# The first loads of every stage issued in the stage in front of it, through a shared region of on-chip memory

## The chip, the cores and the metric

The kernel runs on one core of one Trainium2 chip. A core has a matrix engine (TensorE, PE in the rows), a vector engine (VectorE, DVE), an activation engine (ScalarE, ACT), a general engine (GpSimd, POOL) and an engine that mostly issues DMAs (SyncE, SP; the issuing itself stands in the rows as SPq). Its 16 DMA engines carry data between the chip's main memory and SBUF, the on-chip memory of 128 partitions. The metric is the device time of one execution in microseconds, lower is better.

## The reference, cut to what matters

The input is 2 images of 32 x 32 positions with 512 channels. Three blocks follow one another:

```
x = conv_block(x)                       # windowed attention, then an MLP
t = tokens(x)                           # 2 x 1024 rows of 512
t = t + attention(layernorm(t))         # 16 heads of 32, rotary positions, all 1024 keys
t = t + mixture(layernorm(t))           # 32 experts, 4 per row, and a shared one

# conv_block: 14 x 14 windows of the padded image (9 windows per image)
qkv = xf @ qkv_w + qkv_b + xf @ lora_a @ lora_b * 2
attn = softmax(q*scale @ k.T + rel_h + rel_w)       # 16 heads of 32
x = shortcut + unpartition((attn @ v) @ proj_w + proj_b)
x = x + gelu(layernorm(x) @ mlp_w1 + mlp_b1) @ mlp_w2 + mlp_b2

# mixture: the 4 best of 32 experts among the 4 best of 8 groups, capacity 320 rows
shared = silu(xf @ sg) * (xf @ su) @ sd
out_e  = silu(buf @ wg) * (buf @ wu) @ wd
```

## The kernel before

The program is five stages, A to E, each a block of its own for all engines. A block ends when all of its engines, and the transfers that they wait for, are done; only then does the next begin, and its first instruction on SyncE is its first load. What one stage leaves for the next goes through main memory.

**A, `window_qkv` (line 42).** Rows are normalised, turned and multiplied into q, k and v; the relative terms r of the windows are computed too. For each image SyncE stores, in a loop in hardware (`Fori`, line 198), twelve "units": four of q, four of r, four of k (line 201), and behind each unit of r the value rows of two tiles as 16 small DMAs (line 162). Values leave through two buffers `a_v`, which VectorE refills in line 388 when their stores have landed. The stage waits at its end for the last stores of k.

**B, `window_attention` (line 546).** 16 steps of two heads; a step's operands stand in one of 4 slots (q and k in three stacks A, B and C, and v: 20 loads from scratch memory, and 3 of a constant `pick`). SyncE issues the loads of all four slots (lines 643 to 648), then line 659, a semaphore increment that lets GpSimd write its first output (line 857), then per step the loads four steps on and the store of the output (line 656). The first matrix products are the score maxima of line 690.

**C, `proj_mlp_qkv` (line 1269).** Four chunks of 512 rows: projection (line 1586 fills two PSUM buffers in turn), MLP, normalisation, q, k and v. SyncE loads the projection's weights, the chunk's `oT` and `xin`, and then 11 MB of other weights. GpSimd adds the bias to `xin` (line 1399) when that and two small constants, the bias row and `c_ident`, which ScalarE's queue loads (line 1441), are there; VectorE's line 1530 takes each projection tile with that `xin`, so that the third tile needs the first one taken.

**D, `whole_attention` (line 929).** 16 steps of two heads, 4 slots of three loads each (lines 1003 to 1005); a loop in hardware runs all but the last body of 4 steps. Line 1046 fills the score maxima. SyncE also clears the experts' buffer `xbuf` and stores the output.

**E, `route`, `experts`, `combine` (lines 1659, 2026, 2371).** SyncE loads `w_out`, the two images' attention outputs, the residual rows T1 and the shared expert's weights (lines 1736 to 1744); TensorE starts with the output projection (line 1954). The 32 experts follow, their weights streamed through two sets of tiles `wg`, `wu`, `wd`.

Of the kernel before, what the change touches and what calls it, by code (L numbers as in the profile page):

```python
# [5 lines left out]
F32 = mybir.dt.float32  # L6
BF16 = mybir.dt.bfloat16
# [6 lines left out]
P = 128  # L14
D = 512
# [26 lines left out]
def window_qkv(nc, t, scr):  # L42
# [16 lines left out]
    with ExitStack() as ctx:  # L59
# [9 lines left out]
        X = sb("a_x", [P, TILES, D])  # L69
# [81 lines left out]
        V_STORES = 2 * TPB  # L151

# [15 lines left out]
        with nc.Block() as block:  # L168
            @block.sync
            def _(sp):  # L170
# [375 lines left out]
def window_attention(nc, t, scr, G):  # L546
# [25 lines left out]
    with ExitStack() as ctx:  # L572
# [9 lines left out]
        QQ = [{x: sb(f"q{x}{s}", [P, 2, G.tokens], BF16) for x in G.stacks} for s in range(SLOTS)]  # L582
        KK = [{x: sb(f"k{x}{s}", [P, 2, G.key_cols], BF16) for x in G.stacks} for s in range(SLOTS)]
        Q, K = ([[{x: both[x][:, a, :] for x in G.stacks} for a in range(2)] for both in tiles] for tiles in (QQ, KK))
        VV = [sb(f"v{s}", [P, G.chunks, 2 * HD]) for s in range(SLOTS)]
# [13 lines left out]
        loaded = [sem(f"loaded{s}") for s in range(SLOTS)]  # L599
# [9 lines left out]
        pick_in = [sem(f"pick_in{p}") for p in range(SLOTS)]  # L609
# [319 lines left out]
def whole_attention(nc, t, scr, spent):  # L929
# [14 lines left out]
    with ExitStack() as ctx:  # L944
# [6 lines left out]
        Q, K = ([sb(f"{n}{i}", [P, TOK]) for i in range(SLOTS // 2)] for n in "qk")  # L951
        maxQ = [sb(f"maxQ{i}", [P, TOK], BF16) for i in range(SLOTS // 2)]
        V = [sb(f"v{s}", [P, KT, ROWS]) for s in range(SLOTS)]
# [6 lines left out]
        weighed, sums, out = ([sb(f"{n}{i}", [P, BANK]) for i in range(2)] for n in ("weighed", "sums", "out"))  # L960
# [6 lines left out]
        loaded = [sem(f"loaded{s}") for s in range(SLOTS)]  # L967
# [26 lines left out]
        with nc.Block() as block:  # L994
            @block.sync
            def _(sp):
# [272 lines left out]
def proj_mlp_qkv(nc, t, scr):  # L1269
# [11 lines left out]
    with ExitStack() as ctx:  # L1281
# [6 lines left out]
        PW = sb("proj_w", [P, DC, D])  # L1288
# [12 lines left out]
        oT = sb("oT", [P, DC, CHUNK])  # L1301
        xin, x1, x2, Z = (sb(n, [P, T, D]) for n in ("xin", "x1", "x2", "z"))
# [12 lines left out]
        w_in = [sem(f"w_in{i}") for i in range(3 + W1_LOADS)]  # L1315
        rows_in, rows_turned, columns_ready = sem("rows_in"), sem("rows_turned"), sem("columns_ready")
        first_in, consts_in, consts_set = sem("first_in"), sem("consts_in"), sem("consts_set")
        x_in, o_in, table_in = sem("x_in"), sem("o_in"), sem("table_in")
# [26 lines left out]
        with nc.Block() as block:  # L1345
            @block.sync
            def _(sp):
# [17 lines left out]
                def body(ck, more):  # L1365
                    if more:
                        sp.wait_ge(a_taken, proj_fill(ck, T - 1) + 3)
                        load_chunk(ck + 1)
                    b, hf = image_half(ck)
# [289 lines left out]
def route(nc, ctx, block, t, scr, weights, slot, weight, row_tiles):  # L1659
# [22 lines left out]
    T1 = sb("t1", [P, TILES, D])  # L1682
    Z = [half[:, k, :] for half in (zLow[:].rearrange("p c (a n) -> p (c a) n", n=D), zHigh[:]) for k in range(TILES // 2)]
    zT = sb("zT", [P, DC, N])
    OW = sb("w_out", [P, DC, D])
    hT = sb("hT", [P, HC, BANK])
    oT = [oT0[:], hT[:].rearrange("p (c a) n -> p c (a n)", c=DC)]
    sg, up, dn = ([sb(f"{n}{i}", [P, BANK]) for i in range(2)] for n in ("silu", "up", "down"))
    ident = sb("ident", [P, P])
    cent, cent_n = sb("cent", [NC, D]), sb("cent_n", [NC, 1])  # L1690
    cent_r = sb("cent_r", [NC, 1])
    centT = sb("centT", [P, DC, NC])
# [23 lines left out]
    w_in, o_in, t_in, consts_in = sem("w_in"), [sem(f"o_in{b}") for b in range(IMAGES)], [sem(f"t_in{q}") for q in range(QUARTERS)], sem("consts_in")  # L1716
# [779 lines left out]
```

## Time and profile before

| what | value |
|---|---|
| device time, median of 3 runs | 3858.38 us (3853.59 to 3866.16) |
| time of the profiled execution | 3864.92 us |
| span of the profiled execution | 3863.0 us |
| mean granted TensorE clock | 0.935 of full speed |
| busy share of the span | TensorE 89%, VectorE 30%, ScalarE 25%, GpSimd 10% |
| DMA | 476.17 MB, mean 123 GB/s |
| first load of B, C, D, E on SyncE | 316.9, 744.8, 1501.1, 2167.6 us |

The share of TensorE is a mean over stages with different limits. The page's slices show the seams of the stages as dips: each slice is 96.6 us, and TensorE's tenths are 3 in the fourth (A to B), 7 in the eighth (B to C), 8 in the sixteenth (C to D) and 7 in the twenty-third (D to E), and mostly 9 from the eighth on. The chain of waits runs through TensorE for 34% of the span. What ends TensorE's idle time at each seam stands in the rows below.

### The profile page before, as it was taken

The numbers are of one execution on the slowest core, as the hardware profiler recorded it, in microseconds if no ns is written. First come the engines' busy times: TensorE is split into PE (matmuls) and PEld (weight loads), VectorE is DVE, ScalarE is ACT, GpSimd is POOL, SyncE is SP. The second block draws the span as 40 slices with busy tenths as digits, with TensorE's granted clock in tenths as the row PEclk, the third lists the DMA queues.
The fourth block names the chain that finished last, engine by engine and source line by source line (L and its number), as shares of the span: only waits on it lengthen the run. The fifth ranks groups of instructions, "written<-read, shape, count | busy, mean of one in ns | idle before, by whom it ended". The sixth has DMA issues, their size and how long they took to land. (4 is left out here: it accounts for less than half of the span.)

```text
span 3863.0 us, 48720 instructions
## 1 busy us (share of the span) xinstructions
PE 3442.9 (89%) x17344; PEld 1580.4 (41%) x17345; DVE 1159.0 (30%) x2148; ACT 955.7 (25%) x1970; POOL 402.5 (10%) x417
## 2 busy tenths in 40 slices
PE   6893889799999998999999799999999989989990
PEld 2552777544444443222222254443344434333440
DVE  4544566403030303666666230000000000000004
ACT  2321555411110100555555211111111111111110
POOL 1100111111020101000000013430000000000007
PEclk8997889899999997999999889999999999999995
DMA  4328877321010102021211501115745384666527
GB/s 138 119 85 217 177 165 168 125 87 42 29 71 0 49 11 66 26 76 50 75 50 58 198 0 46 41 61 206 264 174 205 123 315 147 247 255 260 193 92 217
DMA packets 235123, 476.17 MB, mean 123 GB/s; under 512 B 63399, under 2 KB 64087, under 8 KB 234940
## 3 DMA queue, kind: packets, MB, share of 16 engines
q1 hardware_dynamic: 221660, 443.66, 35.2%
q0 software_dynamic: 10240, 26.67, 2.2%
q10 hardware_dynamic: 3040, 3.44, 0.3%
q8 instruction: 111, 1.82, 0.2%
q14 instruction: 72, 0.59, 0.1%
HBM read 364.90 MB, written 118.73 MB: 125 GB/s over the span
## 5 line engine op out<-in xcount | busy, mean ns | idle before, releaser
L1217 DVE TENSOR_REDUCE d_raw<-d_psM 128x1 f32<-128x512 f32 x512 | 329.4, 684 | 209.6 <-PE d_psM L1046 209.4
L1163 ACT ACTIVATE d_p<-d_psS 128x512 f32<-128x512 f32 x512 | 277.9, 594 | 240.7 <-PE d_psS L1070 239.7
L1046 PE MATMUL d_psM<-d_k,d_q 32*128 32x512 f32 x1024 | 314.8, 681 | 12.2 <-DMA d_v<-v 12.2
L2332 DVE TENSOR_TENSOR e_zT<-e_zT,e_psU 128x512 f32<-128x512 f32 x92 | 63.3, 688 | 731.6 <-PE e_psU L2170 439.3
L1082 PE MATMUL d_psO<-d_p,d_v 128*32 128x512 f32 x1024 | 271.6, 609 | 7.9 <-ACT d_sums L1155 4.2
L1082 PE MATMUL d_psO<-d_p,d_ones 128*32 128x512 f32 x1024 | 271.6, 609 | 0.0
L1070 PE MATMUL d_psS<-d_q,d_k 32*128 32x512 f32 x1024 | 271.6, 602 | 0.0
L1607 PE MATMUL c_psM<-c_xnT,c_w 128*128 128x512 f32 x512 | 223.2, 598 | 3.7 <-ACT c_xnT L1457 3.7
L1616 PE MATMUL c_psA<-c_w,c_hT 128*128 128x512 f32 x512 | 220.4, 592 | 0.0
L2170 PE MATMUL e_psG<-wg,e_zT 128*128 128x512 f32 x480 | 219.3, 599 | 0.0
L2219 PE MATMUL e_psA<-wd,e_hT 128*128 128x512 f32 x480 | 217.4, 595 | 0.0
L2170 PE MATMUL e_psU<-wu,e_zT 128*128 128x512 f32 x480 | 215.9, 592 | 0.0
L2284 ACT ACTIVATE e_zT<-e_psG 128x512 f32<-128x512 f32 x92 | 55.0, 597 | 522.2 <-PE e_psG L2170 413.0
L712 PE MATMUL b_psS<-b_qA,b_kA 128*98 128x56 bf16 (+2 forms) x576 | 130.6, 248 | 28.2 <-ACT b_qC L792 11.4
L1553 DVE TENSOR_TENSOR c_x<-c_psA,c_x 128x512 f32<-128x512 f32 x16 | 11.1, 692 | 473.5 <-PE c_psA L1616 473.5
L1607 PEld LDWEIGHTS c_psM<-c_xnT,c_w 128*128 128x128 f32 x512 | 97.9, 192 | 126.9 <-issue 125.8
L1616 PEld LDWEIGHTS c_psA<-c_w,c_hT 128*128 128x128 f32 x512 | 97.3, 190 | 122.5 <-issue 122.5
L887 DVE TENSOR_REDUCE b_negmax<-b_psM 98x2 f32<-98x392 f32 (+2 forms) x224 | 114.6, 518 | 106.7 <-PE b_psM L690 103.8
L2396 POOL DMA_INDIRECT wg<-out_e,slot x24 | 25.0, 1041 | 1147.8 <-DMA out_e<-e_hT 1140.8
L2170 PEld LDWEIGHTS e_psG<-wg,e_zT 128*128 128x128 f32 x480 | 88.4, 190 | 126.1 <-issue 126.1
L904 DVE RECIPROCAL b_sums<-b_sums 64x196 f32<-64x196 f32 (+1 forms) x144 | 120.3, 845 | 58.5 <-ACT b_sums L820 58.5
L2219 PEld LDWEIGHTS e_psA<-wd,e_hT 128*128 128x128 f32 x480 | 88.5, 190 | 109.7 <-issue 98.5
(254 smaller groups left out, 5312.2 us busy)
## 6 DMA issues: line engine op xcount, KB each, us to landing
wg<-L_ffn_wg SPq DMA_DIRECT2D x32, 2048.0 KB, 9.4
wu<-L_ffn_wu SPq DMA_DIRECT2D x32, 2048.0 KB, 11.6
wd<-L_ffn_wd SPq DMA_DIRECT2D x32, 2048.0 KB, 10.9
xbuf<-d_zeros SPq DMA_DIRECT2D x16, 1280.0 KB, 6.8
e_zT<-xbuf SPq DMA_DIRECT2D x33, 512.0 KB, 10.3
out_e<-e_hT SPq DMA_DIRECT2D x32, 512.0 KB, 10.2
b_kA<-k SPq DMA_DIRECT2D x64, 220.5 KB
k<-a_pieces SPq DMA_DIRECT2D x8, 1323.0 KB, 4.8
```

Of the source, the lines that this page charges most:

```text
L712: mm = pe.matmul(psS[a][buf][0:G.key_rows, j * nq:(j + 1) * nq], K[p][a][x][:, G.keys(kb)], Q[p][a][x][:, G.queries(g)], start=(x == "A"), ...
L887: dve.tensor_reduce(negmax[a][0:rows, c:c + m], psM[i % 2][0:rows, 0:m * KEYS].rearrange("p (m k) -> p m k", m=m), AX.X, ALU.max, negate=T ...
L904: done = dve.reciprocal(by, by)
L1046: pe.matmul(psM[bank(p, n)][:], Q[p // 2][r, c * P:(c + 1) * P], K[p // 2][r, h * BANK:(h + 1) * BANK], start=True, stop=True, tile_positi ...
L1070: pe.matmul(psS[bank(p, 2 * i + a)][:], K[p // 2][r, kt * P:(kt + 1) * P], Q[p // 2][r, g * BANK:(g + 1) * BANK], start=False, stop=True, ...
L1082: mm = pe.matmul(psO[at * HD:(at + 1) * HD, :], w, probs[a][i % 2][:], start=(kt == 0), stop=(kt == KT - 1), tile_position=(0, at * HD))
L1163: act.activation(probs[a][i % 2][:], psS[bank(p, n)][:], ACT.Exp).then_inc(exp_done, 1)
L1217: dve.tensor_reduce(raw[:, g, a, c, h:h + 1], psM[bank(p, n)][:], AX.X, ALU.max).then_inc(max_taken, 1)
L1607: mm = pe.matmul(psM[m % 2][:], W1[:, c, m * P:(m + 1) * P], xnT[:, c, :], start=(c == 0), stop=(c == DC - 1))
L1616: mm = pe.matmul(psA[k % 2][:], hT[:, m, k * P:(k + 1) * P], W2[:, m, :], start=(m == 0), stop=(m == MC - 1))
L2170: mm = pe.matmul(ps[(p + u) % 2][:], xT[p][:, d, at:at + P], W[p][:, d, hf * HALF:(hf + 1) * HALF], start=(d == 0), stop=(d == DC - 1))
L2219: mm = pe.matmul(psD[:], hT[(p + u) % 2][:, i, :], WD[p][:, hf * MC + i, :], start=(hf == 0 and i == 0), stop=(hf == 1 and i == MC - 1))
```

## The change

One region of SBUF, 32 KB per partition, is allocated around all stages. It holds A's input rows X first, then B's slot 0, then C's projection weights with `oT`, `xin` and `z`, then the operands of all 4 slots of D with two working tiles, then working tiles of E. Each stage's first loads are issued by SyncE in the stage in front of it, when the region's former content is spent. E's first loads go into tiles of their own (T1, `w_out`) and into the experts' weight tiles, which are allocated ahead of D.

- A: the loop over images becomes Python code, so that every DMA has a constant address. In the second image, slot 0's stack A is loaded ahead of the first k store, stack B ahead of the second, v and the queries of stack C ahead of the third. B then loads only the keys of stack C and its `pick` rows for slot 0.
- B: in the last body, ahead of step 12's output store, C's three first loads.
- C: in the last chunk, after the projection has read the region, D's twelve first loads.
- D: behind the stores of steps 12 to 15, four lots for E.
- E: only the second image's `oT` is left.

Nothing that TensorE, VectorE, ScalarE or GpSimd compute is changed, nor their order.

```diff
-def window_qkv(nc, t, scr):
+def window_qkv(nc, t, scr, region, early):
...
-        X = sb("a_x", [P, TILES, D])
+        X, _ = cut(region, 0, (TILES, D))
...
-                with sp.Fori(0, IMAGES) as it:
+                for it in range(IMAGES):
                     for u, (kind, g) in enumerate(UNITS):
+                        if it == IMAGES - 1 and kind == "k" and g < len(EARLY):
+                            if g == 0:
+                                sp.wait_ge(z_ready, IMAGES * IT)
+                                sp.wait_ge(pads_in, 16 * pads)
+                                for p in range(2):
+                                    sp.wait_ge(stored[p], 16 * (NU // 2 + 1))
+                                    sp.wait_ge(v_stored[p], 16 * V_STORES * (IT // 2 + 1))
+                            early.load(sp, t, scr, EARLY[g])
...
+class FirstSlot:
...
+    def load(self, sp, t, scr, what):
+        if what == "V":
+            keys = scr["v0"][0].rearrange("(c k) d -> k c d", k=self.G.key_rows)[:, :, 0:2 * HD]
+            sp.dma_start(self.v[0:self.G.key_rows], keys).then_inc(self.loaded, 16)
+            what = "C"
+        q_rows, k_rows = self.stacks(scr)[what]
+        for i, (src, piece) in enumerate(q_rows):
+            sp.dma_start(self.q[what][i * HD:(i + 1) * HD, :, :], src[piece, 0:2 * HD, :].rearrange("(a r) n -> r a n", a=2)
+                         ).then_inc(self.loaded, 16)
+        if what == "C":
+            return
...
+class FirstChunk:
+    def load(self, sp, t, scr):
+        sp.dma_start(self.w, t["proj_w"].rearrange("(c p) n -> p c n", p=P)).then_inc(self.w_in, 16)
+        sp.dma_start(self.oT, scr["o0"][0:D, 0:BANK].rearrange("(c p) n -> p c n", p=P)).then_inc(self.o_in, 16)
+        sp.dma_start(self.xin, t["x"][0:BANK, :].rearrange("(k p) d -> p k d", p=P)).then_inc(self.x_in, 16)
...
 # window_attention
                 sp.dma_start(identb[:], t["ident_bf16"]).then_inc(consts_in, 16)
-                for p in range(SLOTS):
+                for i, piece in enumerate(slot0.stacks(scr)[LAST][1]):
+                    sp.dma_start(KK[0][LAST][i * HD:(i + 1) * HD, :, :],
+                                 k3[piece, 0:2 * HD, :].rearrange("(a r) n -> r a n", a=2)).then_inc(loaded[0], 16)
...
+                for p in range(1, SLOTS):
...
                         if more:
                             load(sp, s + SLOTS, p)
+                        elif p == 0:
+                            for i in range(2):
+                                sp.wait_ge(stored[i], 16 * (STEPS // (2 * IMAGES) + 1))
+                            chunk0.load(sp, t, scr)
...
 # proj_mlp_qkv
-                sp.dma_start(PW[:], t["proj_w"].rearrange("(c p) n -> p c n", p=P)).then_inc(w_in[0], 16)
-                load_chunk(0)
...
+                    else:
+                        sp.wait_ge(a_taken, proj_fill(ck, T - 1) + 3)
...
+                        for step in range(FirstSteps.SLOTS):
+                            steps0.load(sp, scr, step)
...
 # whole_attention
-                for p in range(SLOTS):
-                    load(p, p)
...
+                        if not more:
+                            if p == 0:
+                                for i in range(2):
+                                    sp.wait_ge(stored[i], 32 * (STEPS // (2 * IMAGES) + 1))
+                            routing0.load(sp, t, scr, p)
```

SyncE's order, from the last value store to the second k store, stood so before the change (`v0`, `k0`, `q0`, `r0` are the scratch arrays, `a_v` the value buffers, `a_pieces` the unit buffers; the loop's body stands once):

```order
L162 ISA
L162 DMA v0<-a_v1 4x512
L200 REGISTER_ALU
L201 ISA
L201 DMA k0<-a_pieces0 128x3x1764
L200 REGISTER_ALU
L201 ISA
L201 DMA k0<-a_pieces1 128x3x1764
```

The same place after the change, in the second image, where `region` is slot 0 of B:

```order
L180 DMA v0<-a_v1 2x14x512 x4
L180 DMA v0<-a_v1 4x512 x4
L600 DMA region<-q0 32x2x1024 x4
L605 DMA region<-k0 32x2x1764 x4
L227 DMA k0<-a_pieces0 128x3x1764
L600 DMA region<-q0 32x2x1024 x2
L600 DMA region<-r0 32x2x1024 x2
L605 DMA region<-k0 32x2x1764 x2
L609 DMA region<-const_pick 32x2x1764 x2
L227 DMA k0<-a_pieces1 128x3x1764
L596 DMA region<-v0 98x18x64
```

The instructions between two DMAs (ISA, REGISTER_ALU) are gone, and 8 loads and again 8, with 2 of the constant among them, stand ahead of the first two k stores. At the start of B, SyncE's order for slot 0 was this:

```order
L643 DMA b_ident<-const_ident_bf 128x128
L646 DMA b_kB<-const_pick 32x2x1764 x2
L646 DMA b_kC<-const_pick 32x2x1764
L627 DMA b_qA<-q 32x2x1024 x4
L630 DMA b_kA<-k 32x2x1764 x4
L627 DMA b_qB<-q 32x2x1024 x2
L627 DMA b_qB<-r 32x2x1024 x2
L630 DMA b_kB<-k 32x2x1764 x2
L627 DMA b_qC<-q 32x2x1024 x2
L627 DMA b_qC<-r 32x2x1024
L630 DMA b_kC<-k 32x2x1764 x2
L635 DMA b_v<-v 98x18x64
```

And after the change, where slot 1's loads follow the third of these rows:

```order
L787 DMA b_ident<-const_ident_bf 128x128
L789 DMA b_kC<-k 32x2x1764 x2
L791 DMA b_kC<-const_pick 32x2x1764
L795 DMA b_kB<-const_pick 32x2x1764 x2
L795 DMA b_kC<-const_pick 32x2x1764
L771 DMA b_qA<-q 32x2x1024 x4
L774 DMA b_kA<-k 32x2x1764 x4
```

Three loads are left of slot 0, and everything behind them comes 20 loads sooner in the queue. At the seam of D and E, SyncE's order was this before (`xbuf` is cleared from `d_zeros`, `o` takes the attention's output):

```order
L1018 DMA xbuf<-d_zeros 128x5x512
L1021 DMA o<-d_out 64x512 x2
L994 UNCONDITIONAL_BRANCH
L1734 UNCONDITIONAL_BRANCH
L1736 DMA e_w_out<-L_attn_w_out 128x4x512
L1738 DMA wg<-o 128x4x1024
L1740 DMA e_t<-t 128x4x512 x2
L1738 DMA e_hT<-o 128x4x1024
L1740 DMA e_t<-t 128x4x512 x2
L1742 DMA wg<-L_ffn_sg 128x4x1024
L1743 DMA wu<-L_ffn_su 128x4x1024
L1744 DMA wd<-L_ffn_sd 128x8x512
```

After the change, from step 13's output stores on; `w_out` and the first half of `o` stand in the same way behind step 12's stores (the two branches are the end of D and the start of E, `region` is here the second image's `oT`):

```order
L1172 DMA o<-d_out 64x512 x2
L680 DMA early_t<-t 128x4x512 x4
L1169 DMA xbuf<-d_zeros 128x5x512
L1172 DMA o<-d_out 64x512 x2
L684 DMA wg<-L_ffn_sg 128x4x1024
L684 DMA wu<-L_ffn_su 128x4x1024
L1169 DMA xbuf<-d_zeros 128x5x512
L1172 DMA o<-d_out 64x512 x2
L686 DMA wd<-L_ffn_sd 128x8x512
L1147 UNCONDITIONAL_BRANCH
L1900 UNCONDITIONAL_BRANCH
L1902 DMA region<-o 128x4x1024
```

All that the routing needs first stands ahead of the end of D; one load, the second image's `oT`, is behind it.

## Rows read from the trace of the kernel before

**Rows 1.** Waits of TensorE, whole span: line, releaser: total us, times, longest us

```profile
PE b_psM L690 <- DMA b_v<-v: 35.7, 1, 35.7
PE e_psA L1954 <- DMA wg<-o: 25.0, 1, 25.0
...
PE c_psA L1586 <- DMA c_oT<-o: 16.0, 1, 16.0
...
PE a_psV L424 <- DVE a_v L388: 12.5, 5, 3.1
```

**Rows 2.** Timeline of SyncE, image 1 of stage A: start us, us, operation, count

```profile
245.73 10.34 SPq L162 DMA_DIRECT2D v<-a_v  x16
256.25 0.41 SPq L201 DMA_DIRECT2D r<-a_pieces  x1
...
291.38 7.19 SPq L201 DMA_DIRECT2D k<-a_pieces  x2
```

**Rows 3.** Who waited for line 162's value stores: us, times

```profile
  DVE a_v L388: 44.7, 12
```

**Rows 4.** Timelines of SyncE, VectorE and GpSimd at the start of stage B

```profile
318.69 1.84 SPq L627 DMA_DIRECT2D b_qA<-q  x4
...
328.07 8.78 SPq L646 DMA_DIRECT2D b_kB<-const_pick  x2
...
332.43 0.09 DVE L876 MEMSET b_ones<- 128x32 f32 x1
...
386.89 1.41 POOL L857 TENSOR_TENSOR b_out<-b_weighed,b_sums 64x196 f32<-64x196 f32 x3 [88.14 <-SPq L659]
```

**Rows 5.** Windows: us, each engine's busy us, granted clock, DMA share, GB/s

```profile
290.00:318.00 28.00, 13.38 (x32) 5.61 (x30) 17.86 (x21) 8.80 (x14) 6.17 (x3) 0.83 0.51 201
318.80:339.05 20.25, 0.00 (x1) 0.01 (x1) 11.43 (x9) 0.00 (x0) 0.00 (x0) 0.50 1.07 229
```

**Rows 6.** Key stores (page, DMA issues) and line 656's attention stores, to landing

```profile
k<-a_pieces SPq DMA_DIRECT2D x8, 1323.0 KB, 4.8
...
DMA to landing us min/median/max: 2.8/9.2/10.5
```

**Rows 7.** Timelines of SyncE, GpSimd, VectorE, start of C; c_ident's load

```profile
744.84 0.43 SPq L1356 DMA_DIRECT2D c_proj_w<-L_conv_proj_w  x1
...
759.21 4.51 POOL L1399 TENSOR_TENSOR c_xin<-c_xin,c_proj_b 128x2048 f32<-128x2048 f32 x1 [17.71 <-DMA c_xin<-x]
...
773.38 0.69 DVE L1530 TENSOR_TENSOR c_x<-c_psA,c_xin 128x512 f32<-128x512 f32 x1 [2.74 <-PE c_psA L1586]
...
L1441 ACTq DMA_DIRECT2D c_ident<-const_ident x1: 450/450/450, 745.3 to 745.3; - x1
...
DMA to landing us min/median/max: 8.0/8.0/8.0
```

**Rows 8.** Start of D: timelines, clock windows, line 1046's matmuls; line 1217 (page)

```profile
1502.31 0.48 DVE L1207 MEMSET d_zeros<- 128x512 f32 x1
...
1510.16 2.07 PE L1046 MATMUL d_psM<-d_k,d_q 32*128 32x512 f32 x4 [12.16 <-DMA d_v<-v]
...
1502.00:1503.00 1.00, 0.00 (x0) 0.00 (x0) 0.74 (x2) 0.00 (x0) 0.00 (x0) 0.96 0.27 74
1503.00:1504.00 1.00, 0.00 (x0) 0.00 (x0) 0.00 (x0) 0.00 (x0) 0.00 (x0) 0.50 1.01 266
...
L1046 PE MATMUL d_psM<-d_k,d_q x68: 1052/1056/1217, 1510.2 to 1545.5; 32*128 32x512 f32 x68
...
L1046 PE MATMUL d_psM<-d_k,d_q x72: 587/638/692, 1559.9 to 1599.7; 32*128 32x512 f32 x72
...
L1217 DVE TENSOR_REDUCE d_raw<-d_psM 128x1 f32<-128x512 f32 x512 | 329.4, 684 | 209.6 <-PE d_psM L1046 209.4
```

**Rows 9.** Timelines of VectorE and TensorE at the start of E

```profile
2167.85 0.17 DVE L1824 MEMSET e_ones<- 128x128 bf16 x1
...
2180.28 10.17 PE L1954 MATMUL e_psA<-e_w_out,wg 128*128 128x512 f32 x17 [25.02 <-DMA wg<-o]
```

More of the change, by code:

```diff
@@ L39, with cut @@
 BANK = 512
-def window_qkv(nc, t, scr):
+SHARED_TILE = TILES * D
+def cut(region, at, shape, dt=F32):
+    words = 1
+    for n in shape:
+        words *= n
+    words = words // 2 if dt == BF16 else words
+    piece = region[:, at:at + words]
+    if dt != F32:
+        piece = piece.bitcast(dt)
+    if len(shape) == 2:
+        return piece.rearrange("p (a b) -> p a b", b=shape[1]), at + words
+    return piece, at + words
+def window_qkv(nc, t, scr, region, early):
     MT = D // P
@@ new lines, with __init__, load @@
+class FirstSteps:
+    SLOTS = 4
+    def __init__(self, nc, ctx, region):
+        at, self.q, self.k, self.v = 0, [], [], []
+        for _ in range(self.SLOTS // 2):
+            for of in (self.q, self.k):
+                tile, at = cut(region, at, (TOK,))
+                of.append(tile)
+        for _ in range(self.SLOTS):
+            tile, at = cut(region, at, (TOK // P, 2 * HD))
+            self.v.append(tile)
+        self.weighed, self.sums = [], []
+        for of in (self.weighed, self.sums):
+            for _ in range(2):
+                tile, at = cut(region, at, (BANK,))
+                of.append(tile)
+        assert at <= SHARED_TILE
+        self.loaded = [ctx.enter_context(nc.semaphore(f"steps_loaded{s}")) for s in range(self.SLOTS)]
+    def load(self, sp, scr, s):
+        rows, half = slice(s * 2 * HD, (s + 1) * 2 * HD), slice(s % 2 * 2 * HD, (s % 2 + 1) * 2 * HD)
+        sp.dma_start(self.q[s // 2][half, :], scr["q1"][rows, :]).then_inc(self.loaded[s], 16)
+        sp.dma_start(self.k[s // 2][half, :], scr["k1"][rows, :]).then_inc(self.loaded[s], 16)
+        sp.dma_start(self.v[s], scr["v1"][0].rearrange("(c k) d -> k c d", k=P)[:, :, rows]).then_inc(self.loaded[s], 16)
@@ new lines, with __init__, tile, sem @@
+class FirstRouting:
+    def __init__(self, nc, ctx, weights):
+        def tile(name, shape):
+            return ctx.enter_context(nc.sbuf_tensor("early_" + name, shape, F32))
+        def sem(name):
+            return ctx.enter_context(nc.semaphore("early_" + name))
+        self.T1, self.OW = tile("t1", [P, TILES, D]), tile("w_out", [P, DC, D])
+        self.oT0, self.shared = weights[0][0], weights[1]
+        self.w_in, self.o_in, self.shared_in = sem("w_in"), sem("o_in"), sem("shared_in")
+        self.t_in = [sem(f"t_in{q}") for q in range(N // BANK)]
+    def load(self, sp, t, scr, lot):
+        T = BANK // P
+        if lot == 0:
+            sp.dma_start(self.OW[:], t["w_out"].rearrange("(c p) n -> p c n", p=P)).then_inc(self.w_in, 16)
+            sp.dma_start(self.oT0[:], scr["o1"][0:D, :].rearrange("(c p) n -> p c n", p=P)).then_inc(self.o_in, 16)
+        elif lot == 1:
+            for q in range(N // BANK):
+                sp.dma_start(self.T1[:, q * T:(q + 1) * T, :], scr["t0"][q * BANK:(q + 1) * BANK, :]
+                             .rearrange("(k p) d -> p k d", p=P)).then_inc(self.t_in[q], 16)
+        elif lot == 2:
+            for tile, name in zip(self.shared[0:2], ("sg", "su")):
+                sp.dma_start(tile[:], t[name].rearrange("(c p) n -> p c n", p=P)).then_inc(self.shared_in, 16)
+        else:
+            sp.dma_start(self.shared[2][:], t["sd"].rearrange("(c p) n -> p c n", p=P)).then_inc(self.shared_in, 16)
@@ L551, in window_attention @@
+def window_attention(nc, t, scr, G, slot0, chunk0):
     V = G.name
@@ L959, in whole_attention @@
         maxT = [sb(f"maxT{g}", [P, QC, HEADS_PER_STEP, HD], BF16) for g in range(GROUPS_Q)]
-        weighed, sums, out = ([sb(f"{n}{i}", [P, BANK]) for i in range(2)] for n in ("weighed", "sums", "out"))
+        weighed, sums = steps0.weighed, steps0.sums
+        out = [sb(f"out{i}", [P, BANK]) for i in range(2)]
         zeros = sb("zeros", [P, D])
@@ L1656, in _, with route @@
                 body(CHUNKS - 1, False)
-def route(nc, ctx, block, t, scr, weights, slot, weight, row_tiles):
+def route(nc, ctx, block, t, scr, weights, slot, weight, row_tiles, region, early):
     QUARTER = BANK
```

110 lines of the change are left out of this document (72 added, 38 removed).

## The prediction, made before the changed kernel ran

> **What bounds the kernel now.** I read the page first: TensorE is busy for 89% of the span, so the change can only earn what TensorE idles at the seams. The waits of TensorE come next [rows 1]: 35.7 us for slot 0's values at the start of B, 25.0 us for E's first loads, 16.0 us for C's, and 12.5 us in five waits on VectorE's value buffers in A; D's first wait, 12.16 us, is in the timeline [rows 8]. The loads at the four seams start only when the stage in front has ended, so in these waits the chain is "last store, end of stage, first load, first matrix product". What each seam gives is read from its own timeline: which instruction would be late next if the load were already there.
>
> **A, the loop written out.** In the second image a unit of r occupies SyncE from 245.73 to 256.66: 10.34 us for 16 value stores, 0.65 each, then the next unit's store [rows 2]. Loads with constant addresses at the start of B take 1.84/4 = 0.46 us each [rows 4]. So 16 x (0.65 - 0.46) = 3.0 us less per unit, four units per image. The stores' landing bounds this from the other side, since VectorE waited for line 162's stores 12 times, 44.7 us in all [rows 3]; only what reaches TensorE counts, and that is 12.5 us [rows 1]. Ends 0 and 12.5. I take 7, a little over half, because SyncE, issuing without a break, seems to set most of each wait, and landing the rest.
>
> **A, the early loads.** They put 20 DMAs (8, 8 and 4) ahead of the first three k stores, some 9 us of issue at 0.46 us each, which is as long as SyncE would otherwise wait for the next unit. Slot 0 is 4274 KB by the shapes; 3613 KB go early and 661.5 KB (two keys of stack C and a `pick`) stay. Behind them on SyncE stand the k stores, for which ScalarE and VectorE wait with the unit buffers. From 290 to 318 us the DMA engines are half busy (share 0.51, 201 GB/s) [rows 5], which leaves about 14 us of capacity; 3613 KB at the 229 GB/s of B's first slot [rows 5] are 16.2 us. So some 2 us don't fit, and the last store queues behind the third lot's 825 KB, 3.7 us. Ends: 0 if all fits, 16.2 if everything is serial. I take 3.5. The end of A then moves by 7 - 3.5 = 3.5 us to the front.
>
> **B.** GpSimd's first output waits until 386.89 for line 659, which stands behind all 92 loads of the four slots (23 each); it waited 88.14 us [rows 4]. SyncE is there so late because its issue blocks: the two `pick` rows after slot 0's values took 8.78 us [rows 4] with the DMA share at 1.07 [rows 5]. It is bytes, then, that set this time, and 3613 KB fewer are 16.2 us. The maxima themselves can begin when VectorE's memsets are through (332.52 before [rows 4], the same distance from the stage's start after), instead of at 339.05 where window two of [rows 5] ends; but GpSimd's output is later than both, so the start of the maxima earns nothing more. I take 16.2. The ends are 8.8, if only the one blocked stretch of that row goes, and 17.4, if all goes of the 20.4 us from slot 0's first load to 339.05 but the 3.0 us that 661.5 KB need. A to B: 3.5 + 16.2 = 19.7.
>
> **C.** Its three first loads are in the queue in B's last body, where TensorE waits on nothing of theirs. TensorE could start at once, but `xin` needs GpSimd, and GpSimd needs `c_ident`, issued at 745.3 with 8.0 us to land [rows 7]: 753.3 instead of 759.21. Add 4.51 for the bias, 0.69 for VectorE's first tile, and two more fills at 2.74 + 0.69 = 3.43 us (the third and fourth, which wait for the two PSUM buffers): the fourth tile is taken from 765.4 on instead of 773.38 [rows 7], 8.0 us. TensorE's pause between the second and the third fill may bring it back to the half clock (the stretch before B's first maxima has 0.50 [rows 5]), so I take 7. Ends: 4, if `c_ident` lands no sooner and fills three and four run at the half clock; 13.9, if `c_ident` lands at once and four fills follow 745.1 without a gap (13.7 + 0.7 = 759.5).
>
> **D.** The twelve loads come in C's last chunk. TensorE then waits only for the memsets, which end at 1502.31 + 0.48 = 1502.79; it started at 1510.16 [rows 8]. 7.2 us, ends 6.5 and 7.3, at the same half clock: the granted clock fell from 0.96 to 0.50 at 1503 [rows 8], when TensorE had no work, and I expect the fall to come a moment before or after the earlier start.
>
> **E.** The memsets end at 2167.85 + 0.17 = 2168.02; TensorE started at 2180.28 after a wait of 25.02 [rows 9]. 12.2 us, ends 11.5 and 12.3. The second half of `o`, left to E, has the time of the first image's projections. In D the lots stand behind the output stores, and line 656's stores of the like kind land in 2.8 us on a free queue and 9.2 behind loads [rows 6]; GpSimd needs a buffer back two steps later, so that costs nothing. If this cover were gone, the four last outputs would each be late by some 6 us.
>
> **Sum.** 19.7 + 7 + 7.2 + 12.2 = 46.1 us. The profiled execution took 3864.9 (span 3863.0, 1.9 around it): 3818.8. The median of the runs shown is 6.5 lower; 3858.4 - 46.1 = 3812.
>
> **Rivals.**
>
> *The early loads cost A what they save B.* The k stores of 1323 KB land in 4.8 us now [rows 6]; if each queues behind its lot, A ends later by 8 instead of earlier by 3.5, and with B's 16.2 the seam gives 8 instead of 19.7. Line 656's stores speak for it (2.8 against 9.2 us behind loads [rows 6]), the half idle DMA engines speak against it [rows 5]. Time: 3858.4 - 8 - 26.4 = 3824.
> The Trainium skill, "DMA: Bandwidth & Descriptors", section "Queues, rings and completion order", says that on each DMA engine the descriptors of one issuing engine are consumed in ring order. By that rule a k store can't pass the lot issued before it, and this rival would hold wherever a lot isn't through when its store comes; line 656's 9.2 us agree with it.
>
> *D keeps the full clock.* If D's earlier start catches the clock before its fall, the first 68 fills, which took 35.3 us (1510.2 to 1545.5 at 1056 ns), run at 638 ns [rows 8]. VectorE reduces two fills at a time in 684 ns [rows 8], so 34 x 0.684 = 23.3 is the least, 12 us less at best, 10 with the rest of the step: 3802. Against it: TensorE still idles from 1498.0 (1510.16 - 12.16) to about 1502.9, and before, that same stretch ended in the fall at 1503 [rows 8]. For it: the two moments are so close that a small shift decides.
> The Trainium skill, "TensorE: Matmul & The Clock Gate", Part 1, says that the half rate is the default, into which an idle TensorE falls back, and that activity releases it. The row at 1503 agrees with the fall, and so the rule holds this rival's chance down; that fills alone didn't bring the clock back for 35 us stands in the rows of the fills.
>
> *D's low clock lasts longer: slower than before.* D's first 35 us of fills (1510.2 to 1545.5) ran at the half clock before fills of 638 ns came [rows 8]; if the low clock holds for further steps, each of D's 16 steps (666 us, 41.6 each) costs at most another 41.6. Two steps more give 3812 + 83 = 3895, and it decides from 46.1/41.6 = 1.1 steps on. The place is the start of D, where operands that are already there let fills run in a different rhythm. For it: no row shows what ended the low clock. Against it: VectorE's reduces set the same rhythm as before.
>
> *The early loads don't come early.* Each lot stands behind semaphore waits on SyncE. Where these last until the stage's end, nothing moves at the seams, and only A's loop is left: 3858 - 7 = 3851. Against it: all the conditions are those of the image, step or chunk before.
>
> **How the numbers follow.** Forecast 0.62, early loads that cost A 0.18, full clock 0.12, longer low clock 0.03, loads not early 0.05. This kernel's runs differ by about 0.3% (11.6 us). The first three are all faster by more than that: 0.92. The last is within it: 0.05. Slower: 0.03. With every term at its worse end the sum is 0 - 16.2 + 8.8 + 4 + 6.5 + 11.5 = 14.6 us (3844), with every one at its better end 12.5 + 17.4 + 13.9 + 7.3 + 12.3 = 63.4 us (3795). They don't all fall to one side at once, so I take 3797 to 3830: below, the full clock in D and some 5 us more; above, the first rival with B and C half way to their worse ends.
>
> **What would show it.** A: the distance of two r units' value stores falls from about 11.5 us towards 9, the k stores land later than 4.8 us, and B's first DMA comes at about 313. B: GpSimd's first output 54 us after the stage's start, instead of 70. C: GpSimd starts 8.5 us after the stage's start, instead of 14.4. D: TensorE's first fill within 2 us of the stage's start, at 1056 ns. E: TensorE within 1 us. The forecast is wrong if B's first output doesn't move, or if a stage that isn't at a seam becomes longer.

## The result and the profile after

The changed kernel takes 3833.58 us (median of 5 runs, 3832.29 to 3835.76), beside 3860.8 us of the kernel before (5 runs, 3853.59 to 3866.6). The ratio is 0.9929, 95% interval 0.9914 to 0.9944: 27 us less, where 46 were forecast, and above the stated range. The profiled execution took 3832.8 us (span 3830.9), 32.1 us less than the profiled one of before, which lay 4 us above its median.

The stages, cut at the first DMA of each, in the two profiled executions:

| stage | before, us | after, us | difference | forecast |
|---|---|---|---|---|
| A | 316.9 | 323.0 | +6.1 | -3.5 |
| B | 428.0 | 414.7 | -13.3 | -16.2 |
| C | 756.3 | 753.5 | -2.8 | -7 |
| D | 666.6 | 660.5 | -6.0 | -7.2 |
| E | 1695.3 | 1679.2 | -16.1 | -12.2 |

TensorE's waits after (line, releaser; total us, times, longest), which answer to [rows 1]:

```profile
PE b_psM L843 <- DVEq L1031: 38.3, 1, 38.3
...
PE b_psO L883 <- ACT b_sums L973: 16.2, 15, 12.2
...
PE e_psA L2112 <- DVEq L1983: 13.6, 1, 13.6
...
PE a_psV L450 <- DVE a_v L414: 12.8, 5, 3.0
...
PE d_psM L1202 <- DVEq L1365: 5.3, 1, 5.3
...
PE c_psA L1747 <- DVEq L1663: 4.6, 1, 4.6
...
PE c_psA L1747 <- DVE c_x L1691: 4.1, 1, 4.1
```

None of the first waits of B, C, D and E is for a load any more: they end with a semaphore increment of VectorE that stands behind its memsets. C's 16.0 us became 4.6 and 4.1, D's 12.2 became 5.3, E's 25.0 became 13.6. B's first wait didn't shrink (35.7 before, 38.3 now): TensorE's first matrix product of B comes 16.4 us behind B's first DMA instead of 22.2, but its last one of A ends 21.9 us ahead of that DMA instead of 13.5, because A's last stretch became longer. A 12.2 us wait for ScalarE (longest of line 883) stands behind it, as one of 14.0 us did before:

```profile
PE b_psO L730 <- ACT b_sums L820: 18.3, 16, 14.0
```

The waits on `a_v` in A are what they were.

SyncE's timeline at the end of A (start, duration) is where the forecast broke; it answers to [rows 2]:

```profile
253.43 9.32 SPq L180 DMA_DIRECT2D v<-a_v  x16
...
265.05 8.94 SPq L180 DMA_DIRECT2D v<-a_v  x16
...
276.68 8.95 SPq L180 DMA_DIRECT2D v<-a_v  x16
285.87 1.75 SPq L600 DMA_DIRECT2D region<-q  x4
287.67 1.84 SPq L605 DMA_DIRECT2D region<-k  x4
289.55 0.43 SPq L227 DMA_DIRECT2D k<-a_pieces  x1
290.02 1.85 SPq L600 DMA_DIRECT2D region<-q  x2
...
295.98 0.43 SPq L227 DMA_DIRECT2D k<-a_pieces  x1
...
296.97 13.53 SPq L600 DMA_DIRECT2D region<-q  x2
...
311.01 7.02 SPq L227 DMA_DIRECT2D k<-a_pieces  x2
323.01 0.36 SPq L787 DMA_DIRECT2D b_ident<-const_ident_bf  x1
```

The values' units still begin 11.6 us apart (253.43, 265.05, 276.68; 11.3 to 11.6 before), though each takes SyncE 9 us instead of 10.5. The first two k stores are 6.4 us apart as before (6.8), but the third comes 15.0 us later, at 311.01; before, it came 6.5 us behind the second. B's first DMA is at 323.01.

### The profile page after: what moved, and what is told of

It is laid out like the page before. It is cut to its first block and busy times, and to the rows that moved or that the text cites. A ratio compares the mean times of both kernels' runs of the same rounds, so it can differ in the third digit from the quotient of the medians.

```text
span 3830.9 us, 48383 instructions
## 1 busy us (share of the span) xinstructions
PE 3440.1 (90%) x17343; PEld 1581.4 (41%) x17345; DVE 1158.7 (30%) x2148; ACT 955.4 (25%) x1970; POOL 402.5 (11%) x417
## 3 DMA queue, kind: packets, MB, share of 16 engines
q10 hardware_dynamic: 3040, 3.44, 0.3%
## 5 line engine op out<-in xcount | busy, mean ns | idle before, releaser
L1202 PE MATMUL d_psM<-region 32*128 32x512 f32 x1024 | 314.8, 681 | 5.3 <-DVEq L1365 5.3
L1238 PE MATMUL d_psO<-d_p,region 128*32 128x512 f32 x1024 | 271.6, 609 | 7.9 <-ACT region L1311 4.2
L1226 PE MATMUL d_psS<-region 32*128 32x512 f32 x1024 | 271.8, 602 | 0.0
L2377 PE MATMUL e_psA<-wd,region 128*128 128x512 f32 x480 | 217.4, 595 | 0.0
L1714 DVE TENSOR_TENSOR c_x<-c_psA,c_x 128x512 f32<-128x512 f32 x16 | 11.1, 691 | 473.3 <-PE c_psA L1777 473.3
L2377 PEld LDWEIGHTS e_psA<-wd,region 128*128 128x128 f32 x480 | 88.5, 190 | 109.7 <-issue 98.5
L2364 PE MATMUL e_psA<-wd,region 128*64 128x512 f32 x512 | 120.3, 613 | 12.1 <-ACT region L2447 12.1
```

The costliest lines, as they stand in the source:

```text
L1202: pe.matmul(psM[bank(p, n)][:], Q[p // 2][r, c * P:(c + 1) * P], K[p // 2][r, h * BANK:(h + 1) * BANK], start=True, stop=True, tile_positi ...
L1226: pe.matmul(psS[bank(p, 2 * i + a)][:], K[p // 2][r, kt * P:(kt + 1) * P], Q[p // 2][r, g * BANK:(g + 1) * BANK], start=False, stop=True, ...
L1238: mm = pe.matmul(psO[at * HD:(at + 1) * HD, :], w, probs[a][i % 2][:], start=(kt == 0), stop=(kt == KT - 1), tile_position=(0, at * HD))
L2364: mm = pe.matmul(psD[hf * BIG:(hf + 1) * BIG, :], hT[p][:, i, hf * BIG:(hf + 1) * BIG], WD[p][:, hf * MC + i, :], start=(i == 0), stop=(i ...
L2377: mm = pe.matmul(psD[:], hT[(p + u) % 2][:, i, :], WD[p][:, hf * MC + i, :], start=(hf == 0 and i == 0), stop=(hf == 1 and i == MC - 1))
```

## Experiments

The theory after the result: the first two k stores share the DMA engines with 2788 KB of lots, land late, and hold back ScalarE, which has only two unit buffers `a_pieces`; this costs A some 8 us. The written-out loop earns nothing, since the landing of the value stores sets their rhythm. The rivals: SyncE blocked at the value load (13.53 us behind it, above) is the cause; the lots stand ahead of the stores in one queue; the region or the loop delays A in another way. For B, that GpSimd's wait for SyncE's increment is the only thing that the early loads shorten; for C, that two small constants are late because they share the DMA engines with 11 MB of weights.

The stages of every kernel, from its profiled execution (us), with the ratio to the kernel before, measured beside it:

| kernel | A | B | C | D | E | ratio, 95% interval |
|---|---|---|---|---|---|---|
| before | 316.9 | 428.0 | 756.3 | 666.6 | 1695.3 | 1 |
| changed | 323.0 | 414.7 | 753.5 | 660.5 | 1679.2 | 0.9929, 0.9914 to 0.9944 |
| unroll_only | 315.3 | 426.1 | 756.4 | 666.1 | 1693.7 | 1.0, 0.999 to 1.001 |
| no_early_a | 314.4 | 430.1 | 750.4 | 660.5 | 1679.6 | 0.9954, 0.994 to 0.9967 |
| v_late | 325.7 | 422.2 | 752.6 | 660.5 | 1678.3 | 0.9948, 0.9932 to 0.9964 |
| lots_ahead_of_r | 315.1 | 410.6 | 752.7 | 660.4 | 1676.2 | 0.9915, 0.9901 to 0.9928 |
| lots_on_scalar_queue | 320.2 | 415.3 | 750.3 | 660.8 | 1678.6 | 0.9925, 0.9911 to 0.9939 |
| only_a_to_b | 323.5 | 414.1 | 757.1 | 666.5 | 1692.9 | 0.9989, 0.998 to 0.9998 |
| c_consts_first | 323.6 | 411.3 | 746.9 | 660.7 | 1679.3 | 0.991, 0.9895 to 0.9925 |
| credit_first | 323.1 | 400.4 | 753.6 | 660.4 | 1680.0 | 0.9886, 0.987 to 0.9903 |
| before_credit_first | 315.2 | 409.2 | 757.1 | 664.0 | 1695.2 | 0.9961, 0.9947 to 0.9975 |
| lots_early_credit_consts | 315.8 | 396.0 | 746.9 | 660.7 | 1680.0 | 0.984, 0.9826 to 0.9854 |

**The loop alone (unroll_only).**

```diff
-                with sp.Fori(0, IMAGES) as it:
+                for it in range(IMAGES):
```

> The kernel before with stage A's loop over images written out, and nothing else. If SyncE's issue paced the value stores (the prediction): each unit of r is 3 us shorter where TensorE waits, B's first DMA at about 310 instead of 316.9 us, and the time about 7 us below the kernel before (3854 beside 3861). If the landing of the value stores paces A (the theory after the result, since VectorE's 12 waits on them were 45.2 us with shorter issue, 44.7 before): B's first DMA at 315 to 316 us and the time 0 to 2 us below.

The time is that of the kernel before (3862.19 beside 3861.86 us). In its trace, the waits for line 162's stores (us, times) and SyncE's timeline of the second image's value units:

```profile
  DVE a_v L388: 45.1, 12
...
254.40 9.30 SPq L162 DMA_DIRECT2D v<-a_v  x16
...
266.01 8.96 SPq L162 DMA_DIRECT2D v<-a_v  x16
...
277.64 8.95 SPq L162 DMA_DIRECT2D v<-a_v  x16
```

The issue of a unit fell from 10.5 to 9.0 us, the units come 11.6 us apart (11.3 to 11.6 before), and VectorE waits 45.1 us in 12 times beside 44.7 [rows 3]. So it is the landing, through two buffers `a_v`, that sets the rhythm, and the time SyncE saves becomes time SyncE waits. A is 1.5 us shorter in the profile, within what runs differ.

**No early loads in A (no_early_a).**

```diff
-                            early.load(sp, t, scr, EARLY[g])
...
 # window_attention
+                slot0.load(sp, t, scr, "A")
+                slot0.load(sp, t, scr, "B")
+                slot0.load(sp, t, scr, "V")
```

> The changed kernel without the early loads in A: all of slot 0 is loaded at the start of B, in the order of the changed kernel's lots. Theory: the lots cost A about 8 us (its last k stores land late) and give B 14, so without them A ends at about 315 us, GpSimd's first output comes 70 us after B's first DMA, and the time is 5 to 7 us above the changed kernel's 3834. Rival (the lots cost A little, the missing gain went elsewhere): 13 us above or more. Rival (the lots gain nothing net): within 2 us.

A is 8.6 us shorter than in the changed kernel, B 15.4 us longer; the time is 3842.85 us, 0.25% of 3861 or some 10 us above the changed kernel's, by ratios whose intervals overlap slightly. The lots cost A what was expected (8) and give B a little more than expected (14). The time lies between the 5 to 7 us of the theory and the 13 of the rival; it is the stages that side with the theory.

**The third lot in B (v_late).**

```diff
-        EARLY = ("A", "B", "V")
+        EARLY = ("A", "B")
...
 # window_attention
+                slot0.load(sp, t, scr, "V")
```

> The changed kernel with the third lot (slot 0's values, 1764 rows of 256 bytes, and the three queries of stack C) issued at the start of B instead of ahead of the third k store. If the value load is what blocks SyncE (13.5 us at the DMA behind it): the third k store is issued at about 303 instead of 311 us, A ends at about 316, B's first output comes some 4 us later after B's first DMA, the time is 2 to 4 us below the changed kernel's. If it is the sum of the bytes of lots and k stores: the third k store is still late (307 or later), A ends at about 320, the time is the same within 2 us.

This was to tell whether the block of SyncE at the value load makes A longer; it does not. SyncE's third k store, and VectorE's wait in the unit that it carries:

```profile
310.91 0.40 SPq L227 DMA_DIRECT2D k<-a_pieces  x1
...
305.60 2.13 DVE L402 TENSOR_TENSOR a_rest<-a_kv,a_pieces 128x588 f32<-128x588 f32 x3 [7.63 <-ACT a_pieces L317]
```

The first store was at 291.77, so the third is 19.1 us behind it without any value load (21.5 with it, 13.3 in the kernel before), and B's first DMA is 33.9 us behind that first store (33.5 with the value load, 25.5 in the kernel before). A as a whole is 2.7 us longer than in the changed kernel, since its first k store came 2.2 us later; why it did stays open. In the changed kernel VectorE was through with the third unit at 308.6 us, so the 13.53 us block held its store back by 2.4 us at most, and A's end didn't hang on that store but on the fourth unit, which waited for the landing of the second store. B pays for the later lot with 7.5 us. My first reading of the trace, the long block as the cause, was wrong.

**The lots in SyncE's pause (lots_ahead_of_r).**

```diff
-                        if it == IMAGES - 1 and kind == "k" and g < len(EARLY):
+                        if it == IMAGES - 1 and (kind, g) == ("r", 0):
...
+                            for what in EARLY:
+                                early.load(sp, t, scr, what)
```

> The changed kernel with all three lots issued in the second image's pause of SyncE ahead of the first r store (220 to 242 us, where the DMA engines are busy for a tenth), instead of between the k stores. If the lots' place is what delays A's end: k stores at their old distances, A ends at about 314 us instead of 323, B as in the changed kernel (first output 55 us after its first DMA), the time 7 to 9 us below the changed kernel's 3834. If A's end is late for another cause (the region, the written-out loop): the time is within 2 us of it.

SyncE's timeline, and a window of the lots' time (engines' busy us, clock, DMA share, GB/s):

```profile
221.18 2.55 SPq L600 DMA_DIRECT2D region<-q  x4
...
229.87 7.54 SPq L600 DMA_DIRECT2D region<-q  x2
...
289.67 20.49 SPq L227 DMA_DIRECT2D k<-a_pieces  x4
315.14 0.36 SPq L787 DMA_DIRECT2D b_ident<-const_ident_bf  x1
...
220.00:243.00 23.00, 23.00 (x107) 18.94 (x106) 9.30 (x17) 5.42 (x17) 0.00 (x0) 1.00 0.89 195
```

All lots are issued between 221 and 238 us, the DMA engines are at 0.89 there, and TensorE is busy for the whole window. The four k stores then follow as in the kernel before and land in 4.8 us (median; the longest 6.2), A ends at 315.1. B keeps its gain and adds 4 us. The median is 3828.56 us with runs from 3816.91 to 3832.37 (the profiled execution took 3816.91); the intervals of this ratio and the changed kernel's overlap by a little, so the 8 us of A stand in the trace more firmly than in the time.

**The lots in another queue (lots_on_scalar_queue).**

```diff
 # window_qkv, ScalarE, loop over images written out
                         done.then_inc(high_ready, 1)
+                        if it == IMAGES - 1 and kind == "k" and g < len(EARLY):
...
+                            early.load(act, t, scr, EARLY[g])
```

> The changed kernel with the three lots issued by ScalarE, each right behind ScalarE's own part of the k unit in whose front it stood on SyncE, so that lots and k stores stand in two queues; ScalarE's loop is written out for it. ScalarE spends about 3.7 us on issuing per lot. If the k stores land late (11.9 and 14.3 us for the first two, against 4.8) because they stand behind the lots in one queue: they land in 5 to 7 us here, the third k store comes about 14 us behind the first instead of 21.5, and the time is 2 to 6 us below the changed kernel's 3834. If the lots and stores share the DMA engines and the queue doesn't matter: they still land in 9 us or more, the third k store 19 us or more behind the first, the time is the same or some us longer.

The landing of its first and of its second k store:

```profile
DMA to landing us min/median/max: 14.5/14.5/14.5
...
DMA to landing us min/median/max: 11.1/11.1/11.1
```

They are as late as in the changed kernel (11.9 and 14.3), with nothing ahead of them in SyncE's queue but value stores; the page of this run has 7.14 MB in the other hardware queue, q10, instead of 3.44, so the lots did change queues. The third store is 21.8 us behind the first (309.41 to 287.61), and the time is the changed kernel's (ratios 0.9925 and 0.9929). So the order within the queue isn't what delays them: they share something with the lots. That it is the DMA engines fits their share, 1.01 from 287 to 294 us here; the memory behind them, which both use as well, is not told apart from them by any run. The Trainium skill, "DMA: Bandwidth & Descriptors", section "Issuing engines are not separate DMA queues", says that transfers started by different engines run on the same 16 DMA engines and interleave; these two landings agree with it.

**Only the seam of A and B (only_a_to_b).** C's, D's and E's first loads go back to the start of their stages:

```diff
 # proj_mlp_qkv
+                chunk0.load(sp, t, scr)
...
 # whole_attention
+                for step in range(SLOTS):
+                    steps0.load(sp, scr, step)
...
 # route
+        early.load(sp, t, scr, 0)
+        early.load(sp, t, scr, 1)
```

> The changed kernel with the early loads of C, D and E put back to the start of their own stages; only the seam of A and B and the written-out loop are left. Theory: the other three seams gave 3, 6 and 12 to 13 us, so this kernel is 20 to 24 us above the changed kernel's 3834 and 4 to 7 us below the kernel before. Rival (the prediction's terms): 26 us above.

3859.23 us: 0.6% of 3861, 23 us, above the changed kernel by the ratios, and 4 below the kernel before. The three later seams give nearly all of the change. C, D and E are 3.6, 6.0 and 13.7 us longer than in the changed kernel's profile.

**C's constants ahead of its weights (c_consts_first).**

```diff
+                sp.wait_ge(first_in, 16 * len(FIRST))
                 for i, (dst, src) in enumerate((
                         *((W1[:, :, j * D:(j + 1) * D]
```

> The changed kernel with SyncE waiting, at the start of C, for the bias row and c_ident before it issues the 11 MB of weights. Theory: GpSimd's bias add waits 11.9 us only because these two small loads share the DMA engines with the weights (7.9 us to land); alone c_ident lands in 2 to 3 us, GpSimd starts about 3 us after the stage's start instead of 8.5, and the time is 3 to 5 us lower. Rival: the small loads are slow by themselves (many small rows): no change within 1.5 us. Rival: the weights then come late for TensorE: some us slower.

GpSimd's bias add in its timeline:

```profile
739.73 4.50 POOL L1561 TENSOR_TENSOR region<-region,c_proj_b 128x2048 f32<-128x2048 f32 x1 [8.15 <-DMA c_ident<-const_ident]
```

C began at 734.97, so GpSimd starts 4.8 us behind it instead of 8.5; `c_ident` lands in 4.3 us instead of 7.9, not in the 2 to 3 that I expected. C is 746.9 us, 6.6 shorter than the changed kernel's profile and 5.3 shorter than the mean of the six kernels with the same C (752.2). TensorE waits for no load in C, its pause ahead of the third fill is 0.4 us instead of 4.1, and the time is 3827.01 us, some 7 below the changed kernel's by ratios whose intervals overlap.

**B's increment ahead of its loads (credit_first, before_credit_first).** The same edit in the changed kernel and in the kernel before:

```diff
                 sp.dma_start(identb[:], t["ident_bf16"]).then_inc(consts_in, 16)
...
+                for i in range(2):
+                    sp.sem_inc(stored[i], 16)
...
-                for i in range(2):
-                    sp.sem_inc(stored[i], 16)
                 with sp.Fori(0, BODIES - 1) as it:
```

> The changed kernel with SyncE's semaphore increment, for which GpSimd's first output of B waits, ahead of the loads of the slots instead of behind them. Theory: this wait (82 us until 55 us after B's start) and nothing else stops ScalarE and TensorE in step 0, so GpSimd's first output comes about 42 us after B's start, and the time is about 10 us lower (TensorE's 12.2 us wait goes). Rival: slot 1 to 3's landing (20 us each) is as late: 3 us or less.

> The kernel before with that increment ahead of the loads, and nothing else. If B's gain from the early loads came by way of this increment, the kernel before gets most of it without any early load: GpSimd's first output at about 370 us instead of 387 and 10 to 14 us less time (3847 to 3851). If the gain came from slot 0's data: 3 us or less.

GpSimd's first output in the changed kernel with the edit, and in the kernel before with it:

```profile
361.82 0.59 POOL L1010 TENSOR_TENSOR b_out<-b_weighed,b_sums 64x196 f32<-64x196 f32 x1 [65.82 <-DVE b_sums L1057]
```

```profile
369.86 0.59 POOL L857 TENSOR_TENSOR b_out<-b_weighed,b_sums 64x196 f32<-64x196 f32 x1 [72.94 <-DVE b_sums L904]
```

Its releaser is now VectorE, not SyncE. It comes 38.7 us behind B's first DMA in the first (55.5 in the changed kernel) and 54.7 in the second (70.0). B is 14.3 us shorter in the one and 18.8 in the other; the times are 3820.12 and 3849.45 us, by the ratios 17 below the changed kernel and 15 below the kernel before. Two lines moved in the kernel before shorten B by more than 20 early loads do (13.3), and lower the time by 0.39%. The expectation for the changed kernel, 10 us, was too low: TensorE's 12.2 us wait went, and with it most of the half clock that followed (the granted clock was 0.50 from 375 to 390 us in the changed kernel, of which TensorE worked 10 us, and from 375 to 380 us here, of which it worked 5).

But the increment isn't the only thing that the early loads shorten. With it moved in both kernels, GpSimd's first output is still 16.0 us sooner with the early loads (38.7 instead of 54.7) and B 8.8 us shorter (400.4 instead of 409.2). Without them TensorE starts 6.3 us later (22.5 us behind B's first DMA instead of 16.2), and then it waits for the values, in before_credit_first:

```profile
PE b_psS L712 <- DMA b_v<-v: 10.0, 1, 10.0
```

The changed kernel with the edit has no such wait. In A the lots cost as much as that: A and B together are 723.5 us with these early loads and 724.4 without. So once the increment is moved, loads between the k stores gain next to nothing in the profiles; ahead of the r units they do gain, as the next kernel shows.

**All three together (lots_early_credit_consts).**

> The changed kernel with three edits together: all lots ahead of the second image's r units, B's increment ahead of its loads, C's weights behind its two small constants. Taken one by one in the profiles: A 8 us shorter, B 14, C 6.6. If they add up: A 315, B 397 to 401, C 747, D 660, E 1676 to 1680 us, span about 3797 and a median near 3803, 30 us below the changed kernel and 58 below the kernel before. If the edits of A and B share one wait (slot 0 there sooner and the increment sooner): 10 us more.

3801.19 us, ratio 0.984: by the ratios 34 us below the changed kernel and 62 below the kernel before. The gains add up: A, B and C are 315.8, 396.0 and 746.9 us, A and B together 711.8. It is the fastest kernel of this study.

## Why the prediction missed, step by step

The steps that failed are the two terms for A, and with them the net gain of 3.5 us there: the written-out loop was given 7 us and brought none, and the early loads were given a cost of 3.5 us and cost 8.4. C's term was too large as well.

**The loop written out: wrong.** It was given 7 us on the guess that SyncE's issue sets most of the wait on the value stores. SyncE was busy for nearly the whole period, but that is no proof that it set it: with 1.5 us less issue per unit in unroll_only the period was 11.6 us (11.3 to 11.6 before), and VectorE's waits were 45.1 us instead of 44.7. The term is 0 in the time and at most 1.5 in the profile. The end of 0 stood in the range and should have been taken.

**The early loads in A: mis-sized, 3.5 against 8.4.** (The changed kernel's stretch from the second image's first r store to B's first DMA is 80.35 us, 71.95 before.) I compared bytes with the free capacity of 28 us, as if the lots could spread over it. They came in a burst. The windows of the changed kernel:

```profile
285.87:290.00 4.13, 4.13 (x11) 1.90 (x10) 3.02 (x2) 2.56 (x4) 3.80 (x2) 1.00 0.75 226
290.00:296.00 6.00, 6.00 (x15) 2.66 (x14) 5.60 (x5) 1.40 (x3) 3.73 (x2) 1.00 1.02 294
296.00:311.00 15.00, 5.11 (x12) 1.90 (x10) 5.21 (x5) 3.64 (x6) 0.47 (x1) 0.82 0.88 246
```

From 290 to 296 us the DMA engines are full. The first and the second k store, each taken alone, took to land:

```profile
DMA to landing us min/median/max: 11.9/11.9/11.9
...
DMA to landing us min/median/max: 14.3/14.3/14.3
```

instead of 4.8 [rows 6]. ScalarE's two next casts show what that does (the bracket is the idle time and its releaser):

```profile
301.44 1.88 ACT L317 CAST a_pieces<-a_kv 128x588 bf16<-128x588 f32 x3 [6.47 <-DMA k<-a_pieces]
...
310.41 1.88 ACT L317 CAST a_pieces<-a_kv 128x588 bf16<-128x588 f32 x3 [5.92 <-DMA k<-a_pieces]
```

With two buffers `a_pieces`, unit 3 needs the landing of unit 1's store and unit 4 that of unit 2's; I had named ScalarE and VectorE as those who wait and not priced it. The third store came 15.0 us behind the second instead of 6.5, and from the first r store on A's end moved by as much (the 8.4 us above). The first rival put A's end 8 us later, where it came 6.1 later, and its mechanism holds in part: the stores do wait for the lots, but by what the two queues share and not by order in the queue. In that place the prediction weighed a rule on ring order; lots_on_scalar_queue shows that with the order removed the delay stays.

**B: right in its mechanism, 16.2 against 13.3.** GpSimd's first output, and the two blocks of SyncE on the way there:

```profile
335.62 11.03 SPq L795 DMA_DIRECT2D b_kB<-const_pick  x2
...
356.87 11.68 SPq L795 DMA_DIRECT2D b_kB<-const_pick  x2
...
378.53 1.41 POOL L1010 TENSOR_TENSOR b_out<-b_weighed,b_sums 64x196 f32<-64x196 f32 x3 [82.06 <-SPq L812]
```

The output came 55.5 us behind B's first DMA, where 54 were forecast. The blocks are 11.0 and 11.7 us instead of 9.65 and 9.73 for the same slots, so each block was 1.4 to 2 us longer than before. That the increment's place sets this time was right, and before_credit_first shows what I didn't draw from it: the increment itself needn't wait for bytes at all. That it was bytes which set this time held only for the order in which the instructions stood.

**C: right up to GpSimd, mis-sized behind it, 7 against 2.8 (4.5 as the mean of six kernels with this C beside 756.7 of four with the old one).** The start of C after, by TensorE, GpSimd and VectorE, answers to [rows 7]:

```profile
737.93 9.38 PE L1747 MATMUL c_psA<-region 128*128 128x512 f32 x16 [4.62 <-DVEq L1663]
751.46 9.46 PE L1747 MATMUL c_psA<-region 128*128 128x512 f32 x16 [4.15 <-DVE c_x L1691]
...
746.18 4.49 POOL L1560 TENSOR_TENSOR region<-region,c_proj_b 128x2048 f32<-128x2048 f32 x1 [11.89 <-DMA c_ident<-const_ident]
...
757.51 0.69 DVE L1691 TENSOR_TENSOR c_x<-c_psA,region 128x512 f32<-128x512 f32 x1 [5.52 <-PE c_psA L1747]
760.95 0.69 DVE L1691 TENSOR_TENSOR c_x<-c_psA,region 128x512 f32<-128x512 f32 x1 [2.74 <-PE c_psA L1747]
```

GpSimd started 8.5 us behind the stage's start, as forecast to the tenth. The fourth tile came 23.3 us behind it instead of 28.5: 5.3 us, not 8.0, because the third fill took 5.5 us up to VectorE's add where 2.74 were assumed; TensorE had paused for 4.15 us and ran at the half clock (0.50 from 750 to 755 us). I had named this clock and taken off 1 us for it; it was 2.7. The other 2.5 us went 690 us later: the same sixteen matmuls behind the same pause of 5.55 us in the last chunk, before and after:

```profile
1449.57 7.13 PE L1629 MATMUL c_psM<-c_zT,c_w_qkv 128*128 128x512 f32 x16 [0.91 <-ACT c_zT L1457]
```

```profile
1437.10 9.67 PE L1790 MATMUL c_psM<-c_zT,c_w_qkv 128*128 128x512 f32 x16 [0.87 <-ACT c_zT L1618]
```

In the one the clock is at 1.00 from 1450 us on, with work again since 1444.3; in the other it is still 0.50 from 1435 to 1440 and 0.78 to 1445, with work since 1431.6. The stage C of the same code is 750.3 to 753.6 us long in six kernels: a term of this size differs between kernels with the same code, and no row of before foretells it. What decides when the clock comes back stays open here.

**D: right, 7.2 against 6.0.** TensorE's start and the clock, which answer to [rows 8]:

```profile
1493.41 7.47 PE L1202 MATMUL d_psM<-region 32*128 32x512 f32 x14 [5.34 <-DVEq L1365]
...
1492.00:1493.00 1.00, 0.00 (x0) 0.00 (x0) 0.81 (x2) 0.00 (x0) 0.00 (x0) 1.00 0.15 33
1493.00:1500.00 7.00, 6.58 (x14) 3.50 (x16) 3.27 (x5) 0.00 (x0) 0.00 (x0) 0.53 0.01 2
```

TensorE started 2.2 us behind the stage's start, 6.8 us sooner than before. The clock was at 1.00 in the microsecond ahead of that start and at 0.53 over the next seven: it fell as the fills began, so the rival with the full clock didn't come about. Nor did the longer low clock: the granted clock is 0.50 up to 1530 us and 1.00 from 1540 on, some 40 us from the first fill on, as before (0.50 from 1510 to 1550).

**E: right, and more.** TensorE's first matmul, which answers to [rows 9]:

```profile
2152.04 22.62 PE L2112 MATMUL e_psA<-early_w_out,wg 128*128 128x512 f32 x48 [13.61 <-DVEq L1983]
```

It is 0.3 us behind the stage's first DMA instead of 12.6. The stage's end came 16.1 us sooner in this pair of profiles, 15.4 by the means of eight kernels with the new start (1678.9) and four with the old (1694.3). The start gives 12.3 of that. In the routing GpSimd is ahead by 13.5 (its scatter at 2435.49 instead of 2464.88, less the 15.9 that the stage began sooner). What the last two or three are I didn't find; they fall among the experts.

**Sum.** A accounts for 9.6 us of the missing gain, C for 4.2, B for 2.9, D for 1.2; E gave 3.9 back. That makes 14 us in the pair of profiles, and the remaining 5 are the profiled execution of before, which lay above its median.

## What to carry to other kernels

A transfer that is moved in front of a stage's last stores is paid by whoever waits for the landing of those stores: count the buffers behind them, and look for a stretch in which the DMA engines and the issuing queue both idle, as between 220 and 242 us here (DMA share 0.09). An engine that is busy for the whole period doesn't thereby set it; shortening it alone costs one run and tells. Before loads are moved at all, look at what the late instruction waits for by name: here it was an increment that only stood behind the loads.

## What the runs showed of the hardware that I had not expected

A 1323 KB store that shares the DMA engines with 1394 KB of loads landed in 11.9 and 14.3 us instead of 4.8, and in 14.5 and 11.1 when the loads were issued by another engine: a second queue did not shorten its landing. And `c_ident` landed in 7.9 us beside the weights and in 4.3 ahead of them, so that more than half of the 7.9 is its own way and that of the small loads issued beside it.
